# Last stage of a fused transformer layer: the first quantisation's quotient moved from VectorE to GpSimd

## The chip, the cores and the metric

The kernel runs on one core of a Trainium2 chip. Its engines have queues of their own and meet through semaphores: TensorE (PE, with its weight loads, PEld), VectorE (DVE), ScalarE (ACT), GpSimd (POOL) and SyncE (SP), which here issues the DMAs. The metric is the device time of one execution in microseconds (us), as a median of repeated runs; lower is better.

## What is computed

Input x is [4, 2048, 256] in float32. The layer is a block-sparse attention with residual and layer norm, then a feed-forward part with residual and layer norm. The change lies in the feed-forward part, whose input and hidden activations are quantised to a grid of 4-bit floats by blocks of 16:

```python
def fp4_quant_dequant(x):
    xb = x.reshape(shape[:-1] + (shape[-1] // BLOCK, BLOCK))
    scale = jnp.max(jnp.abs(xb), axis=-1, keepdims=True) / 6.0
    scale = jnp.maximum(scale, jnp.float32(1e-12))
    xn = xb / scale
    idx = jnp.searchsorted(_MID, jnp.abs(xn))
    return (_GRID[idx] * jnp.sign(xn) * scale).reshape(shape)
...
x = _layernorm(x + attention(x))
gate, y = fp4_linear(x, w_gate), fp4_linear(x, w_up)       # 256 -> 704, quantises x and w
x = _layernorm(x + fp4_linear(silu(gate) * y, w_down))     # 704 -> 256, quantises h
```

## The kernel before

Three stages run one after the other: `project` (projections, weights quantised), `attend` (attention), and `finish` (L884 on), the last stage. `finish` takes the 8192 tokens as 64 tiles of 128. It is a software pipeline: in step s, each engine works on tiles of several ages, and `at(k)` is the tile s-k, or None where there is no such tile. Every engine runs its work of a step in the order in which the code lists it, and waits on semaphores that count tiles.

The path of one tile, by lines: TensorE turns the attention's output (L1110), ScalarE and VectorE split it into a high and a low part (`ax_hi` L1185, `ax_lo` L1264), TensorE multiplies by Wo (L1096 to L1098, into `wd_ps`), VectorE adds the residual (L1315) and takes the layer norm's statistics (L1321, L1335), GpSimd turns them into a scale and a shift (L1241 to L1246), ScalarE writes the normed tile `x1` (L1159). This is ages 0 to 2.

The first quantisation is of x1. At age 3 VectorE takes each block's largest magnitude (`x_max`, L1297), its reciprocal (`x_rec`, L1305, kept in PSUM behind the one of the hidden activations), and the quotient `xn` = x1 * 6 * x_rec (L1332). At age 4 ScalarE works out the rounding constant (L1193, L1196: `xs`, `xc`), and GpSimd rounds by two subtractions (L1250, L1252: `xd`) and multiplies by `x_max` (L1255: `xq`). At age 5 TensorE turns `xq` (L1114) into the same PSUM bank as the young tile's attention output, and one `ax_hi` and one `ax_lo` serve both. At age 6 come the gate and up products (L1096 to L1098, into `gu_ps`), at age 7 silu (L1166) and the product h (L1279) and the second quantisation's `h_max`, `h_rec` and `hn` (L1287, L1293, L1301), at age 8 its `hd` on VectorE (L1275) and `hd`, `hq` on GpSimd (L1228, L1231), at age 9 the turn (L1121, with `hT_hi` L1189 and `hT_lo` L1264), at ages 10 and 11 the down product, residual (L1317), norm and store.

Order within one step, where it matters here. GpSimd: bias added to the next tile's input (L1225), `hd`, `hq`, the norms' three small operations, then `xd`, `xd`, `xq` of age 4. VectorE: `hd`, `h`, `ax_lo`, `h_max`, `hT_lo`, `h_rec`, `x_max`, `hn`, `x_rec`, `res1`, `res2`, two `bn_stats`, `xn`, two `bn_aggr`. TensorE: L1110, L1114, L1121, Wo, down, gate and up. TensorE's L1114 of step s waits for the `xq` that GpSimd makes in step s-1.

Of the kernel before, what the change touches and what calls it, by code (L numbers as in the profile page):

```python
# [27 lines left out]
P = 128  # L28
# [51 lines left out]
def wait(eng, sem, count):  # L80

    if not isinstance(count, int) or count > 0:
        eng.wait_ge(sem, count)
# [23 lines left out]
def each_of_block(a):  # L107

    return a.rearrange("p (b o) -> p b o", o=1).broadcast_to([a.shape[0], a.shape[1], QB])
# [775 lines left out]
def finish(nc, x, wo, bo, wq_scr, attn_scr, out):  # L885
# [10 lines left out]
    with ExitStack() as ctx:  # L896
# [120 lines left out]
        hT_ps = ps("hT_ps", [P, 1024], F32)  # L1017
        hT_view = hT_ps[:, 0:FC * P].rearrange("p (c n) -> p c n", n=P)

        rec_ps = ps("rec_ps", [P, 2, HB + XB], F32)  # L1020

        preset = sem("preset")
        a_loaded = [sem(f"a_loaded{i}") for i in range(2)]
# [191 lines left out]
        @block.gpsimd  # L1215
        def _(pool):
            pool.memset(x1[:, :, :, QB:], LEAST).then_inc(preset, 1)
            pool.memset(h[:, :, :, QB:], LEAST).then_inc(preset, 1)
            pool.memset(hq[:, :, FF:], 0.0).then_inc(preset, 1)
            pool.wait_ge(preset, PRESETS)  # L1220

            def step(at):
                if t := at(1):
                    pool.wait_ge(x_loaded[t.odd], t.half * 16 + 16)
                    pool.tensor_tensor(x_in[:, t.odd], x_in[:, t.odd], bob[:], ALU.add).then_inc(biased, 1)  # L1225
                if t := at(8):
                    pool.wait_ge(hd_done, t.n + 1)
                    pool.tensor_tensor(hd[:, t.odd], hc[:, t.odd], hd[:, t.odd], ALU.subtract).then_inc(hg_done, 1)  # L1228
                    wait(pool, hT_done, t.n - 1)
                    pool.wait_ge(hg_done, t.n + 1)  # L1230
                    pool.tensor_tensor(blocks(hq[:, t.odd, 0:FF]), blocks(hd[:, t.odd]),  # L1231
                                       each_of_block(h_max[:, t.odd]), ALU.mult).then_inc(hq_done, 1)
                n, slot, which = norms(at)
                if n is not None:
                    pair = lambda a: a[:].broadcast_to([P, which.stop - which.start])
                    r = root[:, slot, which]
                    if t := at(2):
                        pool.wait_ge(ln1, t.n * LN + LN)
                    if t := at(LAG):
                        pool.wait_ge(ln2, t.n * LN + LN)  # L1240
                    pool.tensor_tensor(r, stats[:, slot, which, 7], pair(eps), ALU.add).then_inc(rooted, 1)  # L1241
                    pool.wait_ge(rooted, 3 * n + 1)
                    pool.tensor_tensor(r, r, pair(half), ALU.pow).then_inc(rooted, 1)
                    pool.wait_ge(less_done, n + 1)
                    pool.wait_ge(rooted, 3 * n + 2)
                    pool.tensor_tensor(shift[:, slot, which], r, less[:, slot, which], ALU.mult).then_inc(rooted, 1)  # L1246
                if t := at(4):
                    pool.wait_ge(xc_done, t.n + 1)
                    wait(pool, xq_done, t.n)
                    pool.tensor_tensor(xd[:], xc[:, t.odd], xn[:, t.odd], ALU.subtract).then_inc(xd_done, 1)  # L1250
                    pool.wait_ge(xd_done, t.n + 1)
                    pool.tensor_tensor(xd[:], xc[:, t.odd], xd[:], ALU.subtract).then_inc(xg_done, 1)  # L1252
                    wait_from(pool, axT_done, t, 2, 1, XK + 1)
                    pool.wait_ge(xg_done, t.n + 1)
                    pool.tensor_tensor(blocks(xq[:, t.odd]), blocks(xd[:]),  # L1255
                                       each_of_block(x_max[:, t.odd]), ALU.mult).then_inc(xq_done, 1)
            run_steps(pool, TILES, LAG, step, 4)

        @block.vector
        def _(dve):  # L1260
# [5 lines left out]
            def step(at):  # L1266


                th, tx, t1, t2 = at(7), at(3), at(1), at(10)
                h_rec = lambda t: rec_ps[:, t.odd, 0:HB]  # L1270
                x_rec = lambda t: rec_ps[:, t.odd, HB:]
                if t := at(8):
                    dve.wait_ge(hc_done, t.n + 1)
                    wait(dve, hq_done, t.n - 1)
                    dve.tensor_tensor(hd[:, t.odd], hc[:, t.odd], hn[:, t.odd], ALU.subtract).then_inc(hd_done, 1)  # L1275
                if t := th:
                    dve.wait_ge(gate_up_done, GU * t.n + GU)
                    dve.wait_ge(silu_done, t.n + 1)
                    dve.tensor_tensor(h[:, t.odd, :, 0:QB], blocks(silu[:, t.odd]), blocks(gu_ps[:, FF:2 * FF]),  # L1279
                                      ALU.mult).then_inc(h_done, 1)  # L1280
                n, odd, chunks = transposed(at)
                if n is not None:
                    low(ax_lo[:, odd, chunks], ax_ps[:, chunks], ax_hi[:, odd, chunks], ax_hi_done, n, ax_lo_done)
                if t := th:
                    dve.wait_ge(h_done, t.n + 1)
                    wait(dve, hq_done, t.n - 1)
                    dve.tensor_reduce(h_max[:, t.odd], h[:, t.odd], AX.X, ALU.max,  # L1287
                                      apply_absolute_value=True).then_inc(h_max_done, 1)
                if t := at(9):
                    low(hT_lo[:, t.odd], hT_view, hT_hi[:, t.odd], hT_hi_done, t.n, hT_lo_done)  # L1290
                if t := th:
                    dve.wait_ge(h_max_done, t.n + 1)
                    dve.reciprocal(h_rec(t), h_max[:, t.odd]).then_inc(h_rec_done, 1)  # L1293
                if t := tx:
                    dve.wait_ge(x1_done, t.n + 1)
                    wait(dve, xq_done, t.n - 1)
                    dve.tensor_reduce(x_max[:, t.odd], x1[:, t.odd], AX.X, ALU.max,  # L1297
                                      apply_absolute_value=True).then_inc(x_max_done, 1)
                if t := th:
                    dve.wait_ge(h_rec_done, t.n + 1)  # L1300
                    dve.scalar_tensor_tensor(blocks(hn[:, t.odd]), h[:, t.odd, :, 0:QB], 6.0 * SHORT,  # L1301
                                             each_of_block(h_rec(t)), ALU.mult, ALU.mult).then_inc(hn_done, 1)
                if t := tx:
                    dve.wait_ge(x_max_done, t.n + 1)
                    dve.reciprocal(x_rec(t), x_max[:, t.odd]).then_inc(x_rec_done, 1)  # L1305
                if t := t1:
                    dve.wait_ge(wo_done, t.n + 1)
                    dve.wait_ge(biased, t.n + 1)
                    wait(dve, x1_done, t.n - 1)
                if t := t2:  # L1310
                    dve.wait_ge(down_done, t.n + 1)
                    dve.wait_ge(kept[t.odd], t.half * 16 + 16)
                    wait(dve, y_done, t.n - 1)
                if t := t1:
                    dve.tensor_tensor(res1[:, t.odd], wo_ps, x_in[:, t.odd], ALU.add).then_inc(ln1, 1)  # L1315
                if t := t2:
                    dve.tensor_tensor(blocks(res2[:, t.odd]), blocks(down_ps), x1_kept[:, t.n, :, 0:QB],  # L1317
                                      ALU.add).then_inc(ln2, 1)
                if t := t1:
                    dve.wait_ge(ln1, t.n * LN + 1)  # L1320
                    dve.bn_stats(stats[:, t.odd, 0, 0:6], res1[:, t.odd]).then_inc(ln1, 1)  # L1321
                if t := t2:
                    dve.wait_ge(ln2, t.n * LN + 1)
                    dve.bn_stats(stats[:, 1 - t.odd, 1, 0:6], res2[:, t.odd]).then_inc(ln2, 1)
                if t := t1:
                    dve.wait_ge(ln1, t.n * LN + 2)
                if t := t2:
                    dve.wait_ge(ln2, t.n * LN + 2)
                if t := tx:
                    dve.wait_ge(x_rec_done, t.n + 1)  # L1330
                    wait(dve, xd_done, t.n - 1)
                    dve.scalar_tensor_tensor(blocks(xn[:, t.odd]), x1[:, t.odd, :, 0:QB], 6.0 * SHORT,  # L1332
                                             each_of_block(x_rec(t)), ALU.mult, ALU.mult).then_inc(xn_done, 1)
                if t := t1:
                    dve.bn_aggr(stats[:, t.odd, 0, 6:8], stats[:, t.odd, 0, 0:6]).then_inc(ln1, 1)  # L1335
                if t := t2:
                    dve.bn_aggr(stats[:, 1 - t.odd, 1, 6:8], stats[:, 1 - t.odd, 1, 0:6]).then_inc(ln2, 1)
# [34 lines left out]
```

## Time and profile before

| | |
|---|---|
| median of 3 runs (lowest, highest) | 1430.97 us (1427.37, 1433.18) |
| profiled execution, its own time | 1439.81 us |
| span of that execution | 1437.9 us |
| busy share over the span: PE, DVE, ACT, POOL | 89%, 72%, 52%, 42% |
| granted TensorE clock, mean | 0.952 of full |

The shares over the whole span mix three stages. The last stage takes the last 550 us or so; in it DVE and PE are busy nearly all the time and POOL most of it. Times in the trace are counted from the span's start.

### The profile page before, as it was taken

The numbers are of one execution on the slowest core, as the hardware profiler recorded it, in microseconds if no ns is written. First come the engines' busy times: TensorE is split into PE (matmuls) and PEld (weight loads), VectorE is DVE, ScalarE is ACT, GpSimd is POOL, SyncE is SP. The second block draws the span as 40 slices with busy tenths as digits, with TensorE's granted clock in tenths as the row PEclk, the third lists the DMA queues.
The fourth block names the chain that finished last, engine by engine and source line by source line (L and its number), as shares of the span: only waits on it lengthen the run. The fifth ranks groups of instructions, "written<-read, shape, count | busy, mean of one in ns | idle before, by whom it ended". The sixth has DMA issues, their size and how long they took to land. (4 is left out here: it accounts for less than half of the span.)

```text
span 1437.9 us, 34913 instructions
## 1 busy us (share of the span) xinstructions
PE 1284.3 (89%) x11332; PEld 1077.6 (75%) x11332; DVE 1035.3 (72%) x2081; ACT 752.7 (52%) x1134; POOL 603.8 (42%) x704
## 2 busy tenths in 40 slices
PE   6988915999999998999999994799999999999997
PEld 5877814777777777777777763689999999999986
DVE  4874554656666666666666642699999999999996
ACT  3333300555555555555555553466666666666664
POOL 0130052222112222112222200698888888888885
PEclk9999965999999999999999997799999999999999
DMA  7999966787777778777778713322222222222200
GB/s 237 314 314 282 327 137 91 97 120 118 105 105 112 106 114 116 104 109 109 108 112 119 104 33 102 75 64 61 75 62 72 63 71 65 68 67 67 67 31 30
DMA packets 182649, 162.87 MB, mean 113 GB/s; under 512 B 86668, under 2 KB 154892, under 8 KB 176396
## 3 DMA queue, kind: packets, MB, share of 16 engines
q1 hardware_dynamic: 182600, 162.24, 55.2%
q8 instruction: 28, 0.46, 0.1%
q14 instruction: 21, 0.17, 0.0%
HBM read 90.18 MB, written 61.54 MB: 106 GB/s over the span
## 5 line engine op out<-in xcount | busy, mean ns | idle before, releaser
L783 ACT ACTIVATE at_prob<-at_exp_ps 128x1024 f32<-128x1024 f32 x320 | 310.6, 1022 | 290.6 <-PE at_exp_ps L628 290.6
L816 DVE TENSOR_REDUCE at_mx<-at_max_ps 128x2 f32<-128x384 f32 x480 | 249.7, 553 | 189.5 <-PE at_max_ps L613 189.3
L586 POOL CAST at_qs<-at_q_in 64x2048 fp32r<-64x2048 f32 x64 | 121.2, 1894 | 490.7 <-DMA at_q_in<-parts 469.3
L613 PE MATMUL at_max_ps<-at_ks,at_qs 128*128 128x192 f32 (+1 forms) x992 | 184.9, 297 | 86.6 <-POOL at_qs L586 43.3
L613 PEld LDWEIGHTS at_max_ps<-at_ks,at_qs 128*128 128x128 f32 x992 | 154.6, 200 | 136.1 <-issue 105.6
L628 PE MATMUL at_exp_ps<-at_qs,at_ks 128*128 128x128 f32 (+2 forms) x1056 | 212.0, 340 | 0.5 <-DMA at_qs<-at_m_lo 0.5
L645 PE MATMUL at_o_ps<-at_prob,at_vals 128*17 128x64 f32 (+3 forms) x4608 | 201.0, 287 | 0.0
L628 PEld LDWEIGHTS at_exp_ps<-at_qs,at_ks 128*128 128x128 f32 x1056 | 154.4, 195 | 14.6 <-ACT at_prob L783 1.6
L645 PEld LDWEIGHTS at_o_ps<-at_prob,at_vals 128*17 128x17 f32 x4608 | 123.3, 98 | 47.9 <-issue 20.1
L1096 PE MATMUL fi_gu_ps<-fi_wgu_hi,fi_ax_hi 128*128 128x512 f32 (+1 forms) x384 | 145.2, 378 | 1.8 <-DVE fi_h L1279 1.8
L1097 PE MATMUL fi_gu_ps<-fi_wgu_hi,fi_ax_lo 128*128 128x512 f32 (+1 forms) x384 | 145.0, 378 | 0.0
L1098 PE MATMUL fi_gu_ps<-fi_wgu_lo,fi_ax_hi 128*128 128x512 f32 (+1 forms) x384 | 144.7, 377 | 0.0
L1200 ACT ACTIVATE fi_hs<-fi_hn 128x704 f32<-128x704 f32 x64 | 51.0, 796 | 170.9 <-DVE fi_hn L1301 170.9
L1228 POOL TENSOR_TENSOR fi_hd<-fi_hc,fi_hd 128x704 f32<-128x704 bf16 x64 | 99.3, 1551 | 50.3 <-DVE fi_hd L1275 50.3
L824 DVE TENSOR_REDUCE at_mx<-at_max_ps 128x1 f32<-128x512 f32 x128 | 88.2, 689 | 40.2 <-PE at_max_ps L617 37.4
L1096 PE MATMUL fi_wd_ps<-fi_wd_hi,fi_hT_hi 128*128 128x256 f32 x384 | 109.8, 286 | 1.5 <-DVE fi_res L1317 0.9
L1098 PE MATMUL fi_wd_ps<-fi_wd_lo,fi_hT_hi 128*128 128x256 f32 x384 | 108.8, 283 | 0.0
L1097 PE MATMUL fi_wd_ps<-fi_wd_hi,fi_hT_lo 128*128 128x256 f32 x384 | 108.8, 283 | 0.0
L1231 POOL TENSOR_TENSOR fi_hq<-fi_hd,fi_h_max 128x704 f32<-128x704 f32 x64 | 89.2, 1393 | 9.0
L1096 PEld LDWEIGHTS fi_gu_ps<-fi_wgu_hi,fi_ax_hi 128*128 128x128 f32 x384 | 73.1, 190 | 13.2 <-issue 2.0
L1098 PEld LDWEIGHTS fi_gu_ps<-fi_wgu_lo,fi_ax_hi 128*128 128x128 f32 x384 | 72.9, 190 | 10.8
L1097 PEld LDWEIGHTS fi_gu_ps<-fi_wgu_hi,fi_ax_lo 128*128 128x128 f32 x384 | 72.9, 190 | 10.5
(150 smaller groups left out, 2751.4 us busy)
## 6 DMA issues: line engine op xcount, KB each, us to landing
at_q_in<-parts SPq DMA_DIRECT2D x192, 128.0 KB, 4.6
at_ks<-parts SPq DMA_DIRECT2D x192, 128.0 KB, 7.7
parts<-pr_part_hi SPq DMA_DIRECT2D x32, 512.0 KB, 4.5
parts<-pr_part_lo SPq DMA_DIRECT2D x32, 512.0 KB, 6.3
v_scr<-pr_v_out SPq DMA_DIRECT2D x32, 272.0 KB, 7.2
at_vals<-v_scr SPq DMA_DIRECT2D x64, 136.0 KB, 7.4
fi_x_kept<-fi_x SPq DMA_DIRECT2D x64, 136.0 KB, 2.0
pr_x_in<-in_L_attn_x_dram SPq DMA_DIRECT2D x16, 512.0 KB, 7.1
```

What stands on the lines that cost most here:

```text
L586: pool.tensor_copy(qs[buf][rows, :, j], q_in[buf][rows].rearrange("p (b i) -> p b i", i=BLK)).then_inc(q_spread, 1)
L613: last = pe.matmul(out[:, i * WIN:i * WIN + n], q[:, qb].rearrange("p j i -> p (j i)"), k[:, qb * BLK:qb * BLK + n], start=True, stop=True)
L628: return pe.matmul(exp_ps[u % 2][:, at:at + n * P], k[:, t * P:(t + 1) * P], q[:, first:first + n].rearrange("p b j i -> p (b j i)"), star ...
L645: return pe.matmul(o_ps[quad:quad + VC, dst * BLK:(dst + src.stop - src.start) * BLK], vals[buf][:, t, j], blocks[:, u, src, j], start=fir ...
L783: act.activation(prob[:, u], exp_ps[u % 2][:], ACT.Exp, scale=SCALE).then_inc(exp_done, 1)
L816: dve.tensor_reduce(mx[buf][:, 2 * w + 1:2 * w + 3], max_ps[v % 2][:, 0:2 * WIN].rearrange("p (i k) -> p i k", i=2), AX.X, ALU.max).then_i ...
L824: dve.tensor_reduce(mx[buf][:, at:at + 1], max_ps[v % 2][:], AX.X, ALU.max).then_inc(max_taken, 1)
L1096: pe.matmul(dst, lh, rh, start=first, stop=False)
L1097: pe.matmul(dst, ll, rh, start=False, stop=False)
L1098: return pe.matmul(dst, lh, rl, start=False, stop=last_)
L1228: pool.tensor_tensor(hd[:, t.odd], hc[:, t.odd], hd[:, t.odd], ALU.subtract).then_inc(hg_done, 1)
L1231: pool.tensor_tensor(blocks(hq[:, t.odd, 0:FF]), blocks(hd[:, t.odd]), each_of_block(h_max[:, t.odd]), ALU.mult).then_inc(hq_done, 1)
```

## The change

The reciprocals of the first quantisation get a buffer in SBUF of their own. VectorE multiplies them by six in the place where it made the quotient, and GpSimd makes the quotient, as a plain product, after the norms' operations and ahead of `xd` and `xq` of the tile that is one step older.

```diff
-        rec_ps = ps("rec_ps", [P, 2, HB + XB], F32)
+        rec_ps = ps("rec_ps", [P, 2, HB], F32)
+        x_rec = sb("x_rec", [P, 2, XB], F32)
...
                     pool.tensor_tensor(shift[:, slot, which], r, less[:, slot, which], ALU.mult).then_inc(rooted, 1)
+                if t := at(3):
+                    pool.wait_ge(x_rec_done, 2 * t.n + 2)
+                    wait(pool, xd_done, t.n - 1)
+                    pool.tensor_tensor(blocks(xn[:, t.odd]), x1[:, t.odd, :, 0:QB], each_of_block(x_rec[:, t.odd]),
+                                       ALU.mult).then_inc(xn_done, 1)
                 if t := at(4):
                     pool.wait_ge(xc_done, t.n + 1)
...
                 if t := tx:
                     dve.wait_ge(x_max_done, t.n + 1)
-                    dve.reciprocal(x_rec(t), x_max[:, t.odd]).then_inc(x_rec_done, 1)
+                    wait(dve, xn_done, t.n - 1)
+                    dve.reciprocal(x_rec[:, t.odd], x_max[:, t.odd]).then_inc(x_rec_done, 1)
...
                 if t := tx:
-                    dve.wait_ge(x_rec_done, t.n + 1)
-                    wait(dve, xd_done, t.n - 1)
-                    dve.scalar_tensor_tensor(blocks(xn[:, t.odd]), x1[:, t.odd, :, 0:QB], 6.0 * SHORT,
-                                             each_of_block(x_rec(t)), ALU.mult, ALU.mult).then_inc(xn_done, 1)
+                    dve.wait_ge(x_rec_done, 2 * t.n + 1)
+                    dve.tensor_scalar(x_rec[:, t.odd], x_rec[:, t.odd], 6.0 * SHORT, None, ALU.mult).then_inc(x_rec_done, 1)
```

## Rows read from the trace of the kernel before

**Rows 1.** Windows: length, busy us (and count) by engine, clock, DMA share, GB/s.
```profile
1100.00:1150.00 50.00, 50.00 (x332) 45.34 (x331) 49.04 (x102) 33.47 (x66) 41.92 (x57) 1.00 0.25 65
```

**Rows 2.** Chain that ended last, in the last stage, by line.
```profile
by line: PE fi_gu_ps L1096 11.8%; PE fi_gu_ps L1097 11.8%; PE fi_gu_ps L1098 11.7%; PE fi_wd_ps L1096 8.9%; PE fi_wd_ps L1097 8.9%; PE fi_wd_ps L1098 8.8%; PE fi_hT_ps L1121 6.0%; PE fi_ax_ps L1114 3.9%; issue 3.3%; PE fi_ax_ps L1110 2.1%; 
```

**Rows 3.** Timeline of one steady step: start us, length us, engine, line, operation.
```profile
1132.40 0.20 PEld L1114 LDWEIGHTS fi_ax_ps<-fi_ident,fi_xq 128*128 128x128 f32 x2 [0.22 <-POOL fi_xq L1255]
...
1134.60 0.68 DVE L1264 TENSOR_TENSOR fi_ax_lo<-fi_ax_ps,fi_ax_hi 128x512 fp32r<-128x512 f32 x1
...
1136.19 0.40 PE L1096 MATMUL fi_gu_ps<-fi_wgu_hi,fi_ax_hi 128*128 128x512 f32 x1
...
1137.96 0.20 POOL L1246 TENSOR_TENSOR fi_shift<-fi_root,fi_less 128x2 f32<-128x2 f32 x1
...
1138.11 0.69 POOL L1250 TENSOR_TENSOR fi_xd<-fi_xc,fi_xn 128x256 f32<-128x256 bf16 x1
...
1138.80 0.41 DVE L1317 TENSOR_TENSOR fi_res<-fi_wd_ps,fi_x_kept 128x256 f32<-128x256 f32 x1
...
1139.26 0.79 ACT L1203 ACTIVATE fi_hc<-fi_hs 128x704 bf16<-128x704 f32 x1
...
1139.70 0.62 POOL L1255 TENSOR_TENSOR fi_xq<-fi_xd,fi_x_max 128x256 f32<-128x256 f32 x1
...
1139.91 0.42 DVE L1332 SCALAR_TENSOR_TENSOR fi_xn<-fi_x,fi_rec_ps 128x256 f32<-128x256 f32 x1
...
1140.38 0.20 PEld L1114 LDWEIGHTS fi_ax_ps<-fi_ident,fi_xq 128*128 128x128 f32 x2 [0.23 <-POOL fi_xq L1255]
...
1140.40 1.35 DVE L1275 TENSOR_TENSOR fi_hd<-fi_hc,fi_hn 128x704 f32<-128x704 bf16 x1
...
1141.84 1.55 POOL L1228 TENSOR_TENSOR fi_hd<-fi_hc,fi_hd 128x704 f32<-128x704 bf16 x1 [0.83 <-DVE fi_hd L1275]
```

**Rows 4.** Timeline: `hd` on DVE and the neighbouring POOL product, in two orders.
```profile
949.69 0.87 DVE L1275 TENSOR_TENSOR fi_hd<-fi_hc,fi_hn 128x704 f32<-128x704 bf16 x1
...
949.77 1.39 POOL L1225 TENSOR_TENSOR fi_x_in<-fi_x_in,fi_bob 128x256 f32<-128x256 f32 x1
...
1140.28 0.73 POOL L1225 TENSOR_TENSOR fi_x_in<-fi_x_in,fi_bob 128x256 f32<-128x256 f32 x1
```

**Rows 5.** Groups, 950 to 1350 us: count | busy us, mean ns | idle before.
```profile
L1305 DVE RECIPROCAL fi_rec_ps<-fi_x_max 128x16 f32<-128x16 f32 x50 | 12.7, 255 | 0.0
...
L1255 POOL TENSOR_TENSOR fi_xq<-fi_xd,fi_x_max 128x256 f32<-128x256 f32 x50 | 31.2, 624 | 7.2
```

**Rows 6.** Timeline: L1114, then `ax_hi` waiting for it, then `ax_lo`.
```profile
935.28 0.38 PE L1114 MATMUL fi_ax_ps<-fi_ident,fi_xq 128*128 128x128 f32 x2
...
935.70 0.59 ACT L1185 CAST fi_ax_hi<-fi_ax_ps 128x512 fp32r<-128x512 f32 x1 [0.40 <-PE fi_ax_ps L1114]
...
936.32 0.69 DVE L1264 TENSOR_TENSOR fi_ax_lo<-fi_ax_ps,fi_ax_hi 128x512 fp32r<-128x512 f32 x1
```

**Rows 7.** Timeline of PE: the first and the last L1114 that follow a steady step.
```profile
942.21 0.44 PE L1114 MATMUL fi_ax_ps<-fi_ident,fi_xq 128*128 128x128 f32 x2 [1.15 <-POOL fi_xq L1255]
...
1401.87 0.41 PE L1114 MATMUL fi_ax_ps<-fi_ident,fi_xq 128*128 128x128 f32 x2 [0.70 <-POOL fi_xq L1255]
```

**Rows 8.** Timeline of PE: the first L1114 of all.
```profile
909.56 0.69 PE L1114 MATMUL fi_ax_ps<-fi_ident,fi_xq 128*128 128x128 f32 x2 [1.44 <-POOL fi_xq L1255]
```

**Rows 9.** PE timeline behind an idle stretch, and two windows with their clock.
```profile
929.58 0.53 PE L1096 MATMUL fi_gu_ps<-fi_wgu_hi,fi_ax_hi 128*128 128x512 f32 x1 [1.81 <-DVE fi_h L1279]
929.91 0.63 PE L1097 MATMUL fi_gu_ps<-fi_wgu_hi,fi_ax_lo 128*128 128x512 f32 x1
...
933.30 0.39 PE L1096 MATMUL fi_gu_ps<-fi_wgu_hi,fi_ax_hi 128*128 128x512 f32 x1
...
930.00:935.00 5.00, 5.00 (x18) 4.12 (x17) 4.71 (x11) 2.52 (x4) 4.56 (x8) 0.67 0.22 47
...
940.00:945.00 5.00, 3.85 (x31) 3.57 (x30) 4.62 (x10) 4.72 (x9) 4.78 (x6) 1.00 0.25 51
```

More of the change, by code:

```diff
@@ L1269, in step @@
                 th, tx, t1, t2 = at(7), at(3), at(1), at(10)
-                h_rec = lambda t: rec_ps[:, t.odd, 0:HB]
-                x_rec = lambda t: rec_ps[:, t.odd, HB:]
+                h_rec = lambda t: rec_ps[:, t.odd]
                 if t := at(8):
```

## The prediction, made before the changed kernel was run

> **What bounds the kernel now.** I read the windows of the last stage first, since the change touches nothing else. In a steady window of 50 us TensorE counts as busy for all of it at the full clock, VectorE for 49.04 us, GpSimd for 41.92 [rows 1]. Three engines are close together, and the chain of waits alone would mislead: its rows name TensorE almost throughout [rows 2], because a matmul's end is modelled and back-to-back matmuls leave no gap to follow.
>
> So I went to the timeline of one step. The two L1114 rows are one step apart: 1132.40 and 1140.38, 7.98 us [rows 3]. Each carries a wait of 0.22 or 0.23 us for GpSimd's xq, so TensorE has about 0.22 us to spare per step. GpSimd waits 0.83 us for VectorE's hd. VectorE is the one that waits for nobody: hd starts (1140.40) right behind the previous step's last operation, and it took 1.35 us there against 0.87 elsewhere [rows 3, 4]. The bound is VectorE's queue, with TensorE 0.22 us and GpSimd 0.83 us behind it.
>
> What the reader is to see in the step is the order, not the shares. GpSimd ended the norms' last operation at 1137.96 + 0.20 = 1138.16 and was already in xd at 1138.11. VectorE came to xn only at 1139.91. GpSimd ended xq at 1139.70 + 0.62 = 1140.32, and TensorE, waiting for just that, started L1114 at 1140.38 [rows 3].
>
> **The change part by part.** *Taken from VectorE:* one xn of 0.42 us per step. *Given to it:* a product of 128x16 in the same place. The nearest row is the reciprocal of the same shape, 0.255 us; I take 0.20, with ends 0 and 0.255 [rows 5]. VectorE's queue gets shorter by about 0.2 us per step. By itself this is worth at most the 0.22 us that TensorE has to spare.
>
> *Given to GpSimd:* a product of 128x256 with one operand repeated by block. The nearest row is xq, the same shape with the same repetition, 0.62 us [rows 5]; one without the repetition took 0.73 [rows 4]. I take 0.62. By busy time it fits: 41.92 of 50 us is 6.7 us per step, and 7.3 would still be under 7.98.
>
> *The added wait:* this is what decides. GpSimd's xn waits for VectorE's last word on x_rec, and that word is given where xn stood, at 1139.91 in the step shown. GpSimd is ready for it at about 1138.16, some 1.75 us too early. Behind the waiting instruction, in GpSimd's queue, stand xd, xd and xq of the older tile, which need nothing from it, and next step's L1225, hd and hq. TensorE's L1114 waits for that xq; ScalarE's ax_hi for L1114; VectorE's ax_lo for ax_hi; and everything down to x_rec stands behind ax_lo in VectorE's queue. That closes a loop, once around per step:
>
> - L1114 to the start of ax_lo, when ScalarE and VectorE are waiting for it: 936.32 - 935.28 = 1.04 us [rows 6]. (In the steady step it was 2.20, since both were busy with other work, which will now be done by then.)
> - ax_lo to the place of xn: 1139.91 - 1134.60 = 5.31 us, VectorE without a gap [rows 3].
> - the small product, 0.20, and the hop to GpSimd. The hop is that from VectorE's hd, which ended at 1140.40 + 1.35 = 1141.75, to GpSimd's, 1141.84: 0.09 us [rows 3]. Together 0.29.
> - xn on GpSimd: 0.62 us [rows 5].
> - xd, xd, xq: from 1138.11 to 1140.32, 2.21 us [rows 3].
> - the hop to L1114: 1140.38 - 1140.32 = 0.06 us [rows 3].
>
> The sum is 9.53 us, against 7.98 now. One term is still missing. VectorE's hd comes right behind: its operand hc is there at 1139.26 + 0.79 = 1140.05, 0.14 us behind the place of xn [rows 3]. So hd falls into the time in which GpSimd does xn, xd, xd and xq, and hd and a GpSimd product hold each other up. Where hd started first (949.69), L1225 behind it took 1.39 us; undisturbed it takes 0.73 [rows 4]. Where L1225 started first (1140.28), hd took 1.35 instead of 0.87 [rows 3, 4]. Before, this fell on L1225, which nobody waits for. Now it falls on the loop: whichever starts first, one of GpSimd's four products stands behind hd once per step, 1.39 - 0.73 = 0.66 us. With it the loop is 10.19 us, **2.21 us per step more than now**.
>
> The Trainium skill ("SBUF — State Buffer", section "Who interferes with whom") says that a VectorE instruction with two SBUF inputs and a GpSimd instruction that reads SBUF exclude each other, and that the later one waits for the whole of the earlier. Taken at its word the price would be a whole hd, and the end 12 us later than I sum; the rows show a little less than the whole, so I keep 0.66.
>
> How many times: the first L1114 behind a full step is at 942.21; the last of all, at 1401.87, is in step 68 [rows 7]. x1 tiles exist for 64 steps, so GpSimd's last xn is in step 66 and delays the L1114 of step 67. L1114 of step 10 to that of step 67 are 57 times around: 57 x 2.21 = 126 us. The fill before it: from 909.56 to 942.21 are five steps in 32.65 us [rows 7, 8]. Five full loops would be 51.0, that is 18 us more; the first ones lack the hidden activations' work, so the cost lies between 0 and 18, and I take 11. The drain behind step 67 has no xn and stays as it is. So far +137 us.
>
> **The clock.** TensorE's work of a step is about 7.76 us (7.98 - 0.22). In a loop of 10.19 it will stand idle for 2.4 us before each L1114. An idle stretch of 1.81 us was followed by matmuls of 0.63 us where the same ones take 0.39, from 929.6 to 933.3, that is 3.7 us at 1.2 GHz; an idle stretch of 1.15 us was not [rows 7, 9]. If the clock falls, the stretch from L1114 to the first gate-up matmul, 1136.19 - 1132.40 = 3.79 us at the full clock, is longer by half of 3.7 us, 5.6 in all. VectorE needs the down product for res2 at 1.04 + (1138.80 - 1134.60) = 5.24 us behind L1114 [rows 3, 6]. So a fall costs the loop 0.35 us, or nothing where it comes late. I take 0.2 us, 11 us in all. The rest of the low clock lies in the idle 2.4 us.
>
> **Sum.** On the profiled execution: 1439.81 + 126 + 11 + 11 = 1588 us. That execution is 8.84 us above the median of the runs, so the median should be 1430.97 + 148 = **1579 us**.
>
> **The rivals.**
> 1. *The waits line up and hd slips past GpSimd* (no collision on the loop). For: hd could start only when GpSimd is in its small operations, if hc came later than now. Against: hc is there 0.14 us behind. Loop 9.53, 57 x 1.55 = 88, plus 10 for the fill: 1529 us.
> 2. *TensorE's clock stays low in every step* as far as the down product: 2 x 3.79 = 7.58 us behind L1114, 2.34 us too late for res2. 57 x 2.34 = 133 us on top of 137: 1701 us. Against: 3.7 us of work brought the clock back [rows 9]. The Trainium skill ("TensorE: Matmul & The Clock Gate", section "HAM oscillation — how this bites in real kernels") describes a kernel that waits once per piece of work and starts each piece at the low clock again. By that rule each of my steps would begin slow; that the low stretch then ends within the step is what rows show here.
> 3. *The other side: the wait is covered and VectorE's relief counts.* If the scaled reciprocals were posted before GpSimd is through with the norms, xn would run in GpSimd's 0.83 us of slack, VectorE would be 0.2 us shorter per step and TensorE would become the bound: 57 x 0.22 = 13 us less, 1418 us. It decides at the point where GpSimd's xq comes no later than now, so x_rec would have to come 1.75 us earlier relative to GpSimd than the rows show. For: the queues' offsets can shift. Against: the loop above has no slack in it to shift.
> 4. *The change leaves the time as it is,* because the wait and the relief cancel: only by chance, 1431 us.
>
> **How the numbers follow.** The forecast with its own bounds (product 0 to 0.255 on VectorE, 0.62 to 0.73 on GpSimd, clock 0 to 0.35, fill 0 to 18, so about 1545 to 1605) gets 0.75. Rival 1 gets 0.12, rival 2 or something between it and the forecast 0.08, rival 3 gets 0.03, rival 4 gets 0.02. The range, 1526 to 1630, takes in rival 1 and the near part of rival 2. A change of 0.5% is about what a measurement of this kernel can tell from none; faster by more: 0.03, within: 0.02, slower: 0.95.
>
> **What would show it.** In the changed kernel's timeline: L1114 every 10.2 us; in front of it TensorE idle for 2 us or more, put down to GpSimd's xq; GpSimd idle in front of its xn, about 1.5 us, put down to VectorE's new product; ax_lo 1.04 us behind L1114 and the new product 5.3 us behind ax_lo; one of GpSimd's xn, xd, xd, xq longer by some 0.66 us in each step; VectorE idle by some 2 us per step in front of ax_lo; a granted clock below 1 in the steady windows. The prediction is wrong if GpSimd's wait in front of xn is short, or if the step is TensorE's 7.8 us.

## The result and the profile after

The changed kernel takes 1579.96 us (median of 4 runs, 1578.43 to 1581.79) against 1432.08 for the kernel before: a ratio of 1.1038, 95% interval 1.1012 to 1.1064. The forecast was 1579.

The stages ahead of the last one are the same code, but they ended at different times in different profiled executions (GpSimd's first operation of the last stage started at 892.37 us before and at 883.07 after). So the two last stages are compared by themselves: 1437.9 - 892.37 = 545.5 us before, 1577.4 - 883.07 = 694.3 after, **148.8 us more**. The sum had 148.

The same window of 50 us as in [rows 1], in the changed kernel; then a later one, with the clock at full all through:

```profile
1100.00:1150.00 50.00, 41.33 (x251) 37.77 (x250) 35.73 (x79) 26.60 (x49) 36.17 (x46) 0.93 0.18 46
...
1450.00:1500.00 50.00, 38.30 (x254) 34.74 (x253) 34.81 (x76) 25.47 (x49) 39.22 (x50) 1.00 0.19 51
```

No engine is nearly full any more: TensorE 38 to 41 us of 50, VectorE 35, GpSimd 36 to 39. GpSimd got more work per step and is busy for less of the time. That is the mark of a loop of waits, and the view of the waits (who waited for whom: us in total, times, longest), from 1000 to 1350 us, names its links in full:

```profile
ACT fi_ax_hi L1186 <- PE fi_ax_ps L1115: 83.5, 33, 2.6
PEld fi_ax_ps L1115 <- POOL fi_xq L1261: 82.8, 33, 2.7
...
DVE fi_ax_lo L1270 <- ACT fi_ax_hi L1186: 74.0, 33, 2.3
POOL fi_xn L1251 <- DVE fi_x_rec L1337: 70.2, 34, 2.9
```

GpSimd waits for VectorE, TensorE for GpSimd, ScalarE for TensorE, VectorE for ScalarE, each once per step and each for more than 2 us. (Lines have moved by one to six: L1115 is the old L1114, L1261 the old L1255, L1270 the old L1264, L1280 the old L1275.) In the kernel before, only one of the four showed, TensorE's for xq, with 0.22 us per step [rows 3].

One turn of the loop, in the timeline of the changed kernel; these rows answer to [rows 3]:

```profile
1152.33 0.44 PE L1115 MATMUL fi_ax_ps<-fi_ident,fi_xq 128*128 128x128 f32 x2 [1.61 <-POOL fi_xq L1261]
...
1153.50 0.69 DVE L1270 TENSOR_TENSOR fi_ax_lo<-fi_ax_ps,fi_ax_hi 128x512 fp32r<-128x512 f32 x1 [2.07 <-ACT fi_ax_hi L1186]
...
1158.87 0.17 DVE L1337 TENSOR_SCALAR fi_x_rec<-fi_x_rec 128x16 f32<-128x16 f32 x1
...
1159.11 0.86 DVE L1280 TENSOR_TENSOR fi_hd<-fi_hc,fi_hn 128x704 f32<-128x704 bf16 x1
1159.12 1.32 POOL L1251 TENSOR_TENSOR fi_xn<-fi_x,fi_x_rec 128x256 f32<-128x256 f32 x1 [1.93 <-DVE fi_x_rec L1337]
1160.41 0.67 POOL L1256 TENSOR_TENSOR fi_xd<-fi_xc,fi_xn 128x256 f32<-128x256 bf16 x1
...
1161.97 0.62 POOL L1261 TENSOR_TENSOR fi_xq<-fi_xd,fi_x_max 128x256 f32<-128x256 f32 x1
...
1162.65 0.44 PE L1115 MATMUL fi_ax_ps<-fi_ident,fi_xq 128*128 128x128 f32 x2 [2.33 <-POOL fi_xq L1261]
```

| term of the loop | predicted, us | measured here, us |
|---|---|---|
| L1115 to ax_lo | 1.04 | 1153.50 - 1152.33 = 1.17 |
| ax_lo to the small product | 5.31 | 1158.87 - 1153.50 = 5.37 |
| small product and hop | 0.29 | 1159.12 - 1158.87 = 0.25 |
| xn, with hd in its way | 0.62 + 0.66 = 1.28 | 1160.41 - 1159.12 = 1.29 |
| xd, xd, xq | 2.21 | 1162.59 - 1160.41 = 2.18 |
| hop to L1115 | 0.06 | 0.06 |
| sum | 10.19 | 10.32 |

xn and hd started within 0.01 us of each other, and xn took 1.32 us. In this step both xd, which could also have been caught, are at their usual 0.67. Over the steps from 950 to 1350 us some of the price falls on the first xd instead: its mean is 819 ns, against the 681 that it took before, and that of xn 1145 ns, against the 624 of the like product.

```profile
L1256 POOL TENSOR_TENSOR fi_xd<-fi_xc,fi_xn 128x256 f32<-128x256 bf16 x39 | 31.9, 819 | 0.0
```

### The profile page after: what moved, and what is told of

It reads as the page before. It is cut to its first block and busy times, and to the rows that moved or that the text cites. A ratio compares the mean times of both kernels' runs of the same rounds, so it can differ in the third digit from the quotient of the medians.

```text
span 1577.4 us, 35130 instructions
## 1 busy us (share of the span) xinstructions
PE 1289.7 (82%) x11332; PEld 1082.8 (69%) x11332; DVE 1004.1 (64%) x2081; ACT 764.6 (48%) x1134; POOL 670.7 (43%) x768
## 5 line engine op out<-in xcount | busy, mean ns | idle before, releaser
L1115 PE MATMUL fi_ax_ps<-fi_ident,fi_xq 128*128 128x128 f32 x128 | 28.9, 309 | 143.8 <-POOL fi_xq L1261 143.8
L1270 DVE TENSOR_TENSOR fi_ax_lo<-fi_ax_ps,fi_ax_hi 128x512 fp32r<-128x512 f32 (+1 forms) x69 | 45.0, 653 | 149.2 <-ACT fi_ax_hi L1186 149.2
L1251 POOL TENSOR_TENSOR fi_xn<-fi_x,fi_x_rec 128x256 f32<-128x256 f32 x64 | 68.4, 1068 | 128.7 <-DVE fi_x_rec L1337 128.7
L1115 PEld LDWEIGHTS fi_ax_ps<-fi_ident,fi_xq 128*128 128x128 f32 x128 | 13.4, 145 | 159.0 <-POOL fi_xq L1261 148.7
L1186 ACT CAST fi_ax_hi<-fi_ax_ps 128x512 fp32r<-128x512 f32 (+1 forms) x69 | 38.3, 555 | 166.1 <-PE fi_ax_ps L1115 154.6
```

Of the source, the lines that this page charges most:

```text
L1251: pool.tensor_tensor(blocks(xn[:, t.odd]), x1[:, t.odd, :, 0:QB], each_of_block(x_rec[:, t.odd]), ALU.mult).then_inc(xn_done, 1)
```

## Experiments

All are measured against runs of the kernel before on the same chip; chips differ by some us, so ratios are compared. "Step" is the distance of two L1114 (or its like) in the steady part of the trace. e2 and e3 have two runs each, the others four to twelve. In the code cuts below the remarks behind # are added, and in e6 and e7 a block that moves is printed once.

| kernel | ratio to before, 95% interval | step, us |
|---|---|---|
| the change | 1.1038 (1.1012 to 1.1064) | 10.32 |
| e1, xn behind xq | 1.0133 (1.0087 to 1.0179) | 7.82, 8.66, 8.34, 8.35 in turn |
| e2, post early | 1.0466 (1.0410 to 1.0522) | 8.95, every fourth 9.11 |
| e3, wait only | 1.0946 (1.0893 to 1.0999) | 9.8 to 10.03, 20 of 57 at 10.54 to 10.78 |
| e4, product only | 1.0169 (1.0125 to 1.0214) | 7.83, 8.62, 8.38, 8.38 in turn |
| e5, hd out of the way | 1.0812 (1.0781 to 1.0842) | 9.74, every fourth 9.83, a few 10.5 |
| e6, bias behind hq | 1.0018 (1.0004 to 1.0032) | mostly 7.97, between them 8.7 and 7.8 |
| e7, silu early | 0.9929 (0.9904 to 0.9953) | 7.76 |
| e8, reciprocals in SBUF only | 0.9997 (0.9982 to 1.0011) | 7.92, 7.99 |
| e9, e6 and e7 together | 0.9996 (0.9979 to 1.0013) | 7.76, every fourth 8.47 |
| e10, e1 and e7 together | 1.0161 (1.0125 to 1.0196) | as e1 |

### e1: the same operations, xn behind xq

```diff
-                if t := at(3):                       # ahead of xd, xd, xq
-                    pool.wait_ge(x_rec_done, 2 * t.n + 2)
...
                     pool.tensor_tensor(blocks(xq[:, t.odd]), blocks(xd[:]),
                                        each_of_block(x_max[:, t.odd]), ALU.mult).then_inc(xq_done, 1)
+                if t := at(3):                       # behind them
+                    pool.wait_ge(x_rec_done, 2 * t.n + 2)
...
```

> The change with one thing moved: GpSimd's xn stands behind xq instead of ahead of the older tile's xd, xd and xq. If the queue order makes the loop (the theory), the step falls from about 10.3 us to 7.8 to 8.2 us, L1114 no longer has a long wait, and the time is 1420 to 1450 us. If GpSimd's work itself, or reciprocals in SBUF, were the cause (rival), the same operations are all still there and the time stays near 1580 us.

Measured 1445.8 us. Seven eighths of the loss are gone with one block of four lines moved by three operations. So GpSimd's load, the reciprocals in SBUF and the semaphores are not what cost these seven eighths; the place in the queue is. The steps were a little longer than expected (8.29 us in the mean), for a reason that e4 shows.

### e3 and e4: the wait alone, the product alone

```diff
 e3, in the kernel before, on GpSimd:
+                if t := at(3):
+                    pool.wait_ge(xn_done, t.n + 1)
                 if t := at(4):
                     pool.wait_ge(xc_done, t.n + 1)
```
```diff
 e4, in the kernel before, in the same place:
+                if t := at(3):
+                    wait(pool, extra_done, t.n)
+                    pool.tensor_tensor(blocks(extra[:]), blocks(bob[:]), each_of_block(ones[:]),
+                                       ALU.mult).then_inc(extra_done, 1)
                 if t := at(4):
```

> The kernel before with one wait added and nothing else: GpSimd waits, ahead of xd, until VectorE's xn of the younger tile is done. The quotient stays on VectorE. Theory: the same loop without GpSimd's xn: 10.3 - 0.6 (xn) + 0.2 (VectorE's xn is longer than the small product) = 9.9 us a step if hd still stands in the way of GpSimd, 9.2 if not; 57 steps give 1500 to 1545 us. Rival (the moved operation is what costs): at most a few us over 1432.

> The kernel before with one product of 128x256 with a broadcast operand (bias by ones, into a buffer that nobody reads) added to GpSimd's queue in each step where the change has xn, with no wait for VectorE. Theory: GpSimd has 0.83 us of slack in a step of 7.98, so 0.62 more costs 0 to 0.3 us a step: 1432 to 1450 us. Rival (GpSimd is too full for one more operation): over 1480 us.

e3 took 1563.18 us, with no operation added to GpSimd or taken from VectorE. The wait alone makes nine tenths of the loss, and more than I expected for it: the steps are 9.8 to 10.03 us, but 10.54 to 10.78 in 20 of 57, where the clock fell. Those 20 make some 15 us of it; the change itself lost about 5 us in that way, so that without the clock the share is nearer to eight tenths. The view of the waits of e3:

```profile
POOL fi_xd L1252 <- DVE fi_xn L1334: 84.5, 34, 2.9
```

and its groups of GpSimd (950 to 1350 us) show that hd's collision now falls on the two xd instead of on xn, at the same price: 0.51 + 0.11 us over the 0.68 that they took before.

```profile
L1252 POOL TENSOR_TENSOR fi_xd<-fi_xc,fi_xn 128x256 f32<-128x256 bf16 x39 | 46.4, 1189 | 95.5 <-DVE fi_xn L1334 95.5
...
L1254 POOL TENSOR_TENSOR fi_xd<-fi_xc,fi_xd 128x256 f32<-128x256 bf16 x39 | 31.0, 794 | 3.1
```

e4 took 1450.0 us, at the upper end of what I expected. The product alone is not free: GpSimd no longer waits for anyone in e4 and its operations stand end to end through the whole step, so its queue is the bound (e10 tests this), and the collision has moved onto the operation that TensorE waits for (groups of e4, mean ns of one behind the busy us; xq took 624 ns before [rows 5]):

```profile
L1263 POOL TENSOR_TENSOR fi_xq<-fi_xd,fi_x_max 128x256 f32<-128x256 f32 x48 | 52.4, 1092 | 6.9
```

So 0.62 us of work added costs 0.38 us of the mean step (8.31 against 7.93) and 1.7% of time. 8.31 is what GpSimd's operations take without a collision, 7.83, and the 0.47 us by which xq is longer. e1 has nearly the same steps: it has the quotient's cost without the loop's.

### e2: how much the place of the post is worth

```diff
                     dve.reciprocal(x_rec[:, t.odd], x_max[:, t.odd]).then_inc(x_rec_done, 1)
+                    dve.wait_ge(x_rec_done, 2 * t.n + 1)
+                    dve.tensor_scalar(x_rec[:, t.odd], x_rec[:, t.odd], 6.0 * SHORT, None, ALU.mult).then_inc(x_rec_done, 1)
...
                 if t := tx:                           # in its old place, a filler
-                    dve.wait_ge(x_rec_done, 2 * t.n + 1)
-                    dve.tensor_scalar(x_rec[:, t.odd], x_rec[:, t.odd], 6.0 * SHORT, None, ALU.mult).then_inc(x_rec_done, 1)
+                    wait(dve, filled, t.n)
+                    dve.tensor_scalar(filler[:], x_max[:, t.odd], 6.0 * SHORT, None, ALU.mult).then_inc(filled, 1)
```

> The change, but the product of the reciprocals with six is issued right behind the reciprocals, ahead of res1, res2 and the two bn_stats; a filler of the same size and engine stands in its old place, so that the queue stays as long. Theory: GpSimd's xn starts about 1.4 us earlier, so the step is 10.3 - 1.4 = 8.9 us, less what hd now costs otherwise (between 0 and 0.7 us), and 57 steps give 1500 us, at most 40 us less. Rival (GpSimd's load, not the place of the post): no change, 1580 us.

Measured 1494.57 us, the step 8.94 to 9.12. The same word is posted 4.01 us behind ax_lo instead of 5.37, and the 1.36 us give back 1.3 us per step, near to one for one, as a loop must. hd now meets xq (1292 ns in the mean) instead of xn (624), so its price did not go away.

### e5: hd taken out of the loop's way

```diff
-                if t := at(8):                        # hd, first in VectorE's step
...
+                if t := at(8):                        # behind h
+                    dve.wait_ge(hc_done, t.n + 1)
+                    wait(dve, hq_done, t.n - 1)
+                    dve.wait_ge(xq_done, min(t.n + 4, TILES) if isinstance(t.n, int) else t.n + 4)
+                    dve.tensor_tensor(hd[:, t.odd], hc[:, t.odd], hn[:, t.odd], ALU.subtract).then_inc(hd_done, 1)
                 n, odd, chunks = transposed(at)
```

> The change with VectorE's hd moved: it stands behind h and waits until GpSimd has done the xq of the step before, so that it falls into VectorE's idle time and beside GpSimd's L1226, which nobody waits for. Theory (hd holds up one of the four products on the loop by 0.66 us): xn is 0.62 us long again, the step is 9.66 us instead of 10.32, 57 steps give 38 us less, 1542 us. Rival (the 1.25 to 1.33 us of xn are its own, because x1 has a stride of 17 and both operands come from SBUF): xn stays at 1.3 us and the time at 1580 us.

Measured 1543.95 us. The groups of the changed kernel, and then those of e5 (950 to 1350 us):

```profile
L1251 POOL TENSOR_TENSOR fi_xn<-fi_x,fi_x_rec 128x256 f32<-128x256 f32 x39 | 44.6, 1145 | 80.7 <-DVE fi_x_rec L1337 80.7
```
```profile
L1251 POOL TENSOR_TENSOR fi_xn<-fi_x,fi_x_rec 128x256 f32<-128x256 f32 x40 | 25.0, 624 | 50.0 <-DVE fi_x_rec L1338 50.0
```

The operation, its operands and its stride are the same. 1145 ns became 624 when VectorE's hd, with its two operands in SBUF, no longer ran beside it, and the step fell from 10.32 to 9.74 us. This is the collision by itself: 0.58 us of the loop. The rest of the loop stands, and so does a ratio of 1.08.

### e8 and e6: was VectorE's queue the bound before?

```diff
 e8, in the kernel before:
-        rec_ps = ps("rec_ps", [P, 2, HB + XB], F32)
+        rec_ps = ps("rec_ps", [P, 2, HB], F32)
+        x_rec_sb = sb("x_rec", [P, 2, XB], F32)
...
-                x_rec = lambda t: rec_ps[:, t.odd, HB:]
+                x_rec = lambda t: x_rec_sb[:, t.odd]
```
```diff
 e6, in the kernel before, on GpSimd:
-                if t := at(1):                        # first in the step
+                if t := at(1):                        # behind hq
                     pool.wait_ge(x_loaded[t.odd], t.half * 16 + 16)
                     pool.tensor_tensor(x_in[:, t.odd], x_in[:, t.odd], bob[:], ALU.add).then_inc(biased, 1)
```

> The kernel before with only the place of x_rec changed, from PSUM to SBUF: VectorE's xn then has two SBUF operands and falls beside GpSimd's xq. Theory: the two hold each other up, xn or xq is longer by 0.2 to 0.6 us a step, and since VectorE's queue is the bound, the time is 10 to 30 us more, 1437 to 1460 us. It would also say that the reciprocals in SBUF are no part of what the change costs, since there VectorE no longer reads them beside x1. Rival: no change, 1427 to 1432 us.

> The kernel before with GpSimd's bias addition moved behind hq, so that nothing of GpSimd but the end of xq lies beside VectorE's hd. If VectorE's queue with its collision is what bounds the kernel before, hd falls from 1.24 us in the mean to 0.9, and the step from 7.98 us to TensorE's 7.76: 12 us less, 1415 to 1420 us. Rival (TensorE or GpSimd was the bound): no change, or slower, as L1225 is then on GpSimd's path to xq: 1432 us or more.

Both expectations missed: e8 took 1427.47 us, no change, and e6 1430.77, no gain. In neither did VectorE's queue get longer. In e8 GpSimd paid, with xq (820 ns against 624) and with the bias (1378 ns against 872), while hd got shorter, as it did in e6. The groups of hd in the kernel before, in e8 and in e6 (950 to 1350 us), and then VectorE's h with its wait, before and in e8:

```profile
L1275 DVE TENSOR_TENSOR fi_hd<-fi_hc,fi_hn 128x704 f32<-128x704 bf16 x51 | 63.2, 1239 | 0.3
```
```profile
L1276 DVE TENSOR_TENSOR fi_hd<-fi_hc,fi_hn 128x704 f32<-128x704 bf16 x50 | 56.5, 1130 | 0.3
```
```profile
L1275 DVE TENSOR_TENSOR fi_hd<-fi_hc,fi_hn 128x704 f32<-128x704 bf16 x50 | 55.1, 1103 | 0.3
```
```profile
L1279 DVE TENSOR_TENSOR fi_h<-fi_silu,fi_gu_ps 128x704 f32<-128x704 f32 x51 | 45.3, 888 | 4.5 <-ACT fi_silu L1166 3.7
```
```profile
L1280 DVE TENSOR_TENSOR fi_h<-fi_silu,fi_gu_ps 128x704 f32<-128x704 f32 x51 | 45.3, 888 | 11.2 <-ACT fi_silu L1167 11.0
```

Twice VectorE had 0.11 to 0.14 us less to do in a step, and twice the step stayed; VectorE waited for ScalarE's silu instead, in e8 for 11.0 us over 51 steps against 3.7. So VectorE's queue alone was not what set the step. (No run made that queue longer.) The timeline of e8 shows what did:

```profile
1132.72 0.89 DVE L1280 TENSOR_TENSOR fi_h<-fi_silu,fi_gu_ps 128x704 f32<-128x704 f32 x1 [0.26 <-ACT fi_silu L1167]
...
1136.46 0.87 DVE L1302 SCALAR_TENSOR_TENSOR fi_hn<-fi_h,fi_rec_ps 128x704 f32<-128x704 f32 x1
...
1137.37 0.80 ACT L1201 ACTIVATE fi_hs<-fi_hn 128x704 f32<-128x704 f32 x1 [2.71 <-DVE fi_hn L1302]
...
1138.19 0.79 ACT L1204 ACTIVATE fi_hc<-fi_hs 128x704 bf16<-128x704 f32 x1
...
1138.89 0.59 ACT L1160 ACTIVATE fi_x<-fi_res,fi_shift,fi_root 128x256 f32<-128x256 f32 x1
...
1139.39 0.59 ACT L1160 ACTIVATE fi_y_out<-fi_res,fi_shift,fi_root 128x256 f32<-128x256 f32 x1
...
1139.88 0.73 ACT L1167 ACTIVATE fi_silu<-fi_gu_ps 128x704 f32<-128x704 f32 x1
...
1140.64 0.89 DVE L1280 TENSOR_TENSOR fi_h<-fi_silu,fi_gu_ps 128x704 f32<-128x704 f32 x1 [0.19 <-ACT fi_silu L1167]
```

h to h is 7.92 us here (7.99 in other steps), and the chain between them has no gap: VectorE from h to hn, ScalarE's hs, hc, x1, y and silu, and h again. ScalarE is busy for 33 us of 50 and stands idle for 2.7 us in each step, so no table of busy shares shows it as a bound. In the trace of the kernel before, hd ended at 1132.41 + 1.37 = 1133.78 us and silu at 1132.95 + 0.74 = 1133.69, so that VectorE hardly ever waited for ScalarE visibly: the two hid each other.

```profile
1132.41 1.37 DVE L1275 TENSOR_TENSOR fi_hd<-fi_hc,fi_hn 128x704 f32<-128x704 bf16 x1
```
```profile
1132.95 0.74 ACT L1166 ACTIVATE fi_silu<-fi_gu_ps 128x704 f32<-128x704 f32 x1
```

### e7, e9 and e10: the loop taken away

```diff
 e7, in the kernel before, on ScalarE:
-                if t := at(7):                        # first in the step
+                if t := at(6):                        # behind hc, ahead of x1 and y
                     act.wait_ge(gate_up_done, GU * t.n + 2)
                     wait(act, h_done, t.n - 1)
                     act.activation(silu[:, t.odd], gu_ps[:, 0:FF], ACT.Silu).then_inc(silu_done, 1)
```

> The kernel before with ScalarE's silu moved one step earlier, behind hc and ahead of the two normed tiles, instead of behind them. New theory: the kernel before is bound by a loop between VectorE and ScalarE (h to hn 3.74 us, hn to hs 0.91, hs to hc 0.82, hc to x1 0.70, y 0.50, silu 0.49, silu to h 0.76: 7.92 us), and beside it by VectorE's queue with its collision at hd (7.98). With only the first taken away the step stays at about 7.95 us, 1425 to 1430 us. If the loop alone were the bound, it would be 7.76 us a step and 1417 us.

Measured 1424.61 us where the kernel before took 1434.89 on the same chip, a ratio of 0.9929: faster than both kernels, and the only one that is. The step is 7.76 or 7.77 us, TensorE's own work, and L1114 no longer waits. So the loop of VectorE and ScalarE was the bound: taking it away was enough, where shortening VectorE's queue (e6, e8) was not. I had expected the collision to be an equal second bound; the groups of e7 show why it did not act as one.

```profile
L1225 POOL TENSOR_TENSOR fi_x_in<-fi_x_in,fi_bob 128x256 f32<-128x256 f32 x52 | 72.1, 1387 | 0.0
...
L1275 DVE TENSOR_TENSOR fi_hd<-fi_hc,fi_hn 128x704 f32<-128x704 bf16 x52 | 56.3, 1082 | 0.3
```

hd now starts first and L1225, for which nobody waits, pays (1387 ns against the 730 it takes alone). Who pays is settled by who comes first, and with the loop gone the queues settled where it costs nothing. What a full-length hd would cost without the loop, no run shows.

> Both at once: silu early, and GpSimd's bias addition behind hq. New theory: both of the two equal bounds are gone, TensorE's own 7.76 us a step is left, 57 steps x 0.2 us = 11 us less than before, 1415 to 1419 us, with VectorE waiting for TensorE or ScalarE a little in each step. Rival (TensorE's queue or GpSimd's path to xq was the bound all along): no change, 1428 us.

Measured 1434.80 us, no gain over the kernel before: the expectation missed. Three steps of four are 7.76 to 7.83 us, but every fourth is 8.47. With the bias gone from beside hd, the operation there is xq, for which TensorE waits, and once in four steps the collision falls on it: 807 ns in the mean against 624. The bias was the cushion. The rival's number came out, but not its cause: TensorE's 7.76 us stands in three steps of four.

> The change with xn behind xq on GpSimd, and ScalarE's silu one step earlier as well. GpSimd's own operations of a step are then 6.48 us from hd to the end of xq, 0.62 for xn and 0.73 for the bias: 7.83 us without a collision, 8.5 with one, against TensorE's 7.76. If GpSimd's queue is the bound wherever the quotient stands in it, the step stays at 7.9 to 8.3 us, the mean of the order without silu moved being 8.2, and the time is 1432 to 1450 us, above that of the same move of silu without the quotient on GpSimd. If the loop of VectorE and ScalarE was what kept it at 8.2, it falls to 7.8 us and 1425 us.

Measured 1449.19 us, a ratio of 1.0161: the same as e1 and e4, 2.3 hundredths above e7. With one more product on GpSimd, its queue is full (7.83 us of work against TensorE's 7.76, and a collision on top), ahead of xd as in e4 or behind xq, with silu early or late.

## Why the prediction was right, and where it was not

**The loop.** Right, as put: GpSimd's wait stands ahead of the older tile's xd, xd, xq, and closes a loop around four engines. The waits show all four links, e1 takes the loop away by order alone, e3 makes it with the wait alone, and e2 moves it nearly one for one. From the L1114 of step 10 to that of step 67 the changed kernel took 1535.13 - 943.15 = 592.0 us, the one before 451.9 (1394.13 - 942.21): 140.1 more, where 126 + 11 for the clock had been summed. The 3 us between them lie in the kernel before: its mean step is 451.9 / 57 = 7.93 us, and the 7.98 of [rows 3] holds for most steps, but not for the first and the last ones. The fill took 40.8 us from the first L1115, 8.1 more than before (11 had been taken), the stretch ahead of it 2.1 more (none), the drain 1.5 less (none).

**hd's collision.** Right in place and size: 0.66 us foreseen, 1.29 - 0.62 = 0.67 in the step shown, 0.58 by e5. One thing that was said of it was wrong: before, it did not fall on L1225 in the main. VectorE's hd took 1239 ns in the mean where 0.87 us is its own, and L1225 872 where 0.73 is. The sum did not use this. The page "SBUF — State Buffer" of the Trainium skill ("Who interferes with whom") says that a VectorE operation with two SBUF inputs and a GpSimd operation that reads SBUF exclude each other; e5 bears this out (1145 ns to 624), and e3, e2, e4 and e9 show the same price moving to whichever product happens to be there. A whole hd (0.86 us) is a little more than was paid.

**Small terms.** The loop at the full clock is 10.32 us, not 10.19: 0.13 from L1115 to ax_lo and 0.06 from there to the post, less 0.06 on the other terms. That is 7 us of the 140.

**The clock.** Two errors in opposite directions. I had taken 0.2 us in each step. The clock fell in few steps, though TensorE stood idle for 2.3 us in nearly every one: of the 57 steps from step 10 on, seven have a mean granted clock of 0.82 to 0.86, and the others 0.99 or more. Six of the seven (10, 12, 27, 29, 46 and 48) took 11.00 to 11.18 us; the seventh is step 65, in the drain. (Step 64, of 11.20 us, ran at the full clock; there ax_hi came late.) And each of the six cost about 0.8 us, not 0.35. The reason for the size is in VectorE's queue. I had measured the slack of the down product up to res2, but the code waits for it ahead of res1, 0.33 us earlier. The step with a low clock, VectorE:

```profile
1142.35 0.69 DVE L1270 TENSOR_TENSOR fi_ax_lo<-fi_ax_ps,fi_ax_hi 128x512 fp32r<-128x512 f32 x1 [2.33 <-ACT fi_ax_hi L1186]
...
1147.00 0.42 DVE L1321 TENSOR_TENSOR fi_res<-fi_wd_ps,fi_x_in 128x256 f32<-128x256 f32 x1 [0.68 <-PE fi_wd_ps L1099]
```

0.35 + 0.33 is the 0.68 of this wait. Six times 0.8 is 5 us, where 11 had been summed. Rival 2 (1701 us), with a slow start in every step, did not come: 50 steps of 57 had none. The Trainium skill ("TensorE: Matmul & The Clock Gate", "HAM oscillation — how this bites in real kernels") describes a kernel in which every piece behind a wait starts slow, but its waits are longer than the 2.3 us here, and the prediction left that difference out.

**What bounds the kernel before.** This step was wrong. I read "VectorE waits for nobody" as "VectorE's queue is the bound". e6 and e8 made hd in that queue shorter by 0.14 and 0.11 us and the time did not move; e7 showed the bound to be a loop of VectorE and ScalarE of 7.92 to 7.99 us. The error did no harm to the forecast, because the new loop, at 10.2 us, overtakes every bound that the kernel had. It would have harmed rival 3: by e6 and e8, VectorE's shorter queue would not have brought the 13 us that I gave it, even with the wait covered. e1 and e4 show the place where the other side really ends, 1.3 to 1.7% slower, since GpSimd's queue then becomes the bound.

**The margin.** 1579 against 1579.96 is closer than the terms deserve, and that is luck: the loop's small terms came out 7 us short and the clock's 6 too much, the steps of the kernel before were taken 3 us too long and the fill 3 too long as well, and the ends of the stage, taken at nothing, added 0.6.

## What to carry to other kernels

Before an operation moves to another engine's queue, look at what already stands behind the place where it goes in: a wait in an in-order queue delays everything behind it, and if what is delayed feeds the engine that is waited for, the price is a loop, to be summed term by term around all engines. An engine that never waits is not by that the bound; test it by making its queue a little shorter, and look for a chain that returns to the same operation one step later without a gap. Where two engines hold each other up, keep an operation that nobody waits for beside the one that collides.

## What was not expected of the hardware

TensorE stood idle for 2.3 us in front of nearly every L1115 and the granted clock stayed at its full level in most steps, while in the kernel before one idle stretch of 1.81 us was followed by 3.7 us at 1.2 GHz [rows 9]. In e3 an idle stretch of about 2.0 us, in steps of 9.9 us, was followed by a step at a mean clock of 0.84 or 0.85 in 20 cases of the 57, against six of that kind in the changed kernel with its longer idle stretch. In the steady part of neither trace did it happen in two steps running. The length of the idle stretch alone does not tell which it will be.
